# Fused decoder layer: next rows' statistics moved a turn ahead in the attention stage, a last expert unit of three tiles

## The diff under test

In the first stage, a turn now takes the statistics (mean and variance, on VectorE) of group n + 1 instead of n, and normalises the rows of n one by one between the evacuations of Q; their transposes (next_rows) are divided in three parts, placed before the matmul of the kept count, before that of the indices, and after the first kept-query matmuls. They use three PSUM banks, and the fourth holds the score, the kept count and the index columns. The first two turns have an order of their own. The loads of x follow xn_ready as before. In the experts the last unit works three tiles, as at most 2T/128 + 7 = 135 tiles can hold rows, and the vectors of the last norm are loaded after unit 1's tiles.

```diff
@@ -290,6 +290,7 @@
         BANKS = 4
+        FIRST, SECOND = 3, 7
         e_buf = carve(G, KC, P)
@@ -298,6 +299,10 @@
             return ps[side * BANKS + b % BANKS][:, 0:D]
+
+        def rows_bank(b):
+
+            return bank(0, 1 + b % (BANKS - 1))
@@ -449,8 +454,10 @@
                         pool.tensor_tensor(heads(c1), q, per_head(mean_q), ALU.subtract).then_inc(centred, 1)
-                    if n is not None:
+                    if k is None and n is not None:
                         inverse_deviation(pool, n, moments_a, eps_a, rstd_a, norm_next)
+                    elif n is not None:
+                        inverse_deviation(pool, n + 1, moments_a, eps_a, rstd_a, norm_next)
                     if k is not None:
@@ -475,6 +482,8 @@
                             .then_inc(deviation_ready, 1)
+                    if f is not None and k is None:
+                        inverse_deviation(pool, n + 1, moments_a, eps_a, rstd_a, norm_next)
                 turn(None, None, 0)
@@ -515,6 +524,16 @@
 
+                def next_rows(n, seqs):
+
+                    for b in seqs:
+                        pe.wait_ge(xn_ready, n * G + (b + 1))
+                        if b >= BANKS - 1:
+                            pe.wait_ge(xnt_ready, n * G + (b - BANKS + 2))
+                        for c in range(KC):
+                            ins = pe.transpose(rows_bank(b)[:, c * P:(c + 1) * P], xn[:, b, c * P:(c + 1) * P], ident[:, :])
+                        ins.then_inc(xnt_psum, 1)
+
                 def kept_queries(b):
@@ -532,6 +551,7 @@
                     if f is not None:
+                        pe.wait_ge(xnt_ready, f * G + G)
                         project_rows(f, 0, xnt_ready, q_ready, q_psum)
@@ -589,22 +609,28 @@
                         pe.transpose(bank(0, 0)[:, 0:P], score, ident[:, :]).then_inc(score_psum, 1)
                     if k is not None:
                         distances(k, range(BANKS, G))
+                    if n is not None:
+                        next_rows(n, range(FIRST))
                     if f is not None:
                         pe.wait_ge(factor_ready, f + 1)
-                        pe.matmul(bank(0, 1)[:, 0:1], first_head[:, :], factor, start=True, stop=True)\
+                        pe.matmul(bank(0, 0)[:, 0:1], first_head[:, :], factor, start=True, stop=True)\
                           .then_inc(keep_psum, 1)
+                    if n is not None:
+                        next_rows(n, range(FIRST, SECOND))
+                    if f is not None:
                         pe.wait_ge(idx_rows_ready, f + 1)
                         for c in range(KC):
-                            ins = pe.matmul(bank(0, 2)[0:HU, c * G:(c + 1) * G], flat_idx[:, c * HU:(c + 1) * HU],
+                            ins = pe.matmul(bank(0, 0)[0:HU, c * G:(c + 1) * G], flat_idx[:, c * HU:(c + 1) * HU],
                                             seq_rows[:, :, 0], start=True, stop=True)
                         ins.then_inc(idx_cols_psum, 1)
                         if k is not None:
                             pe.wait_ge(dist_sq_ready, k * G + (G + FREE))
                         for b in range(BANKS):
                             kept_queries(b)
+                    if n is not None:
+                        next_rows(n, range(SECOND, G))
+                    if f is not None:
                         pe.wait_ge(idx_cols_ready, f + 1)
-                    if n is not None:
-                        transposes(0, n, xn, xn_ready, 0, xnt_ready, xnt_psum)
                 turn(None, None, 0)
                 turn(0, None, 1)
                 with pe.Fori(0, NG - 2) as g:
@@ -678,7 +704,7 @@
                             act.wait_ge(xnt_psum, n * G + (b + 1))
-                            act.activation(xn_t[:, b, :, :].rearrange("p c n -> p (c n)"), bank(0, b), ACT.Copy)\
+                            act.activation(xn_t[:, b, :, :].rearrange("p c n -> p (c n)"), rows_bank(b), ACT.Copy)\
                                .then_inc(xnt_ready, 1)
@@ -756,8 +782,18 @@
                     dve.wait_ge(idx_cols_psum, f + 1)
-                    dve.tensor_copy(idx_cols, bank(0, 2)[0:HU, 0:KC * G].rearrange("p (c g) -> p c g", c=KC))\
+                    dve.tensor_copy(idx_cols, bank(0, 0)[0:HU, 0:KC * G].rearrange("p (c g) -> p c g", c=KC))\
                        .then_inc(idx_cols_ready, 1)
+
+                def statistics(g):
+
+                    dve.wait_ge(x_loaded, g * 32 + 32)
+                    moments_of(dve, g, lambda b: x_in[:, b, :], stats_a, moments_a, norm=norm_next)
+
+                def normalise_row(b):
+
+                    dve.tensor_scalar(xn[:, b, :], x_in[:, b, :], norm_next[1][:, b, 0:1], norm_next[2][:, b:b + 1],
+                                      ALU.subtract, ALU.mult).then_inc(xn_ready, 1)
@@ -770,8 +806,16 @@
                                               ALU.mult).then_inc(qs_ready, 1)
-                    if f is not None:
-                        evacuate(dve, f, q_buf, b_qv_sb[:, 0:D], q_psum, q_ready, range(G))
+                    first_turn = f is not None and k is None
+                    if f is None and k is None:
+                        statistics(n)
+                    if n is not None and not first_turn:
+                        dve.wait_ge(rstd_a, n + 1)
+                    for b in range(G):
+                        if f is not None:
+                            evacuate(dve, f, q_buf, b_qv_sb[:, 0:D], q_psum, q_ready, [b])
+                        if n is not None and not first_turn:
+                            normalise_row(b)
                     if k is not None:
@@ -786,9 +830,10 @@
                         dve.tensor_scalar(mean_q, sum_q, 1.0 / DK, None, ALU.mult).then_inc(mean_q_done, 1)
-                    if n is not None:
-                        dve.wait_ge(x_loaded, n * 32 + 32)
-                        moments_of(dve, n, lambda b: x_in[:, b, :], stats_a, moments_a, norm=norm_next)
+                    if first_turn:
+                        statistics(n)
+                    elif k is not None and n is not None:
+                        statistics(n + 1)
                     if k is not None:
@@ -852,9 +901,8 @@
                         top_queries(f)
-                    if n is not None:
-                        normalise(dve, n, lambda b: x_in[:, b, :], lambda b: xn[:, b, :], rstd_a, xn_ready,
-                                  norm_next)
+                    if first_turn:
+                        statistics(n + 1)
                 turn(None, None, 0)
@@ -1525,6 +1573,13 @@
 
+        TILES = 2 * T // P + EXPERTS - 1
+        assert NS - U < TILES <= NS
+
+        def tiles_of(m):
+
+            return range(TILES - m * U) if isinstance(m, int) and m == NU - 1 else range(U)
+
         def uses(m, j):
@@ -1566,19 +1621,21 @@
                         sp.dma_start(xs[j][:, u, :], slots[bass.ds(addr[u] * P, P), :]).then_inc(xs_in[j][u], 16)
-                sp.dma_start(b_sb, ln_b.partition_broadcast(P)).then_inc(last_scale_in, 16)
-                sp.dma_start(g_sb, ln_g.partition_broadcast(P)).then_inc(last_scale_in, 16)
+                    if isinstance(m, int) and m == 1:
+                        sp.dma_start(b_sb, ln_b.partition_broadcast(P)).then_inc(last_scale_in, 16)
+                        sp.dma_start(g_sb, ln_g.partition_broadcast(P)).then_inc(last_scale_in, 16)
                 units(sp, unit)
                 sp.wait_ge(held_biased, 2)
                 for j in range(2):
                     for u in range(U):
-                        sp.wait_ge(y_out[j][u], 16 * (NU // 2 + (NU % 2 and j == 0)))
+                        given = sum(m % 2 == j and u in tiles_of(m) for m in range(NU))
+                        sp.wait_ge(y_out[j][u], 16 * given)
 
             @block.gpsimd
             def _(pool):
                 def scatter(m, j, before):
 
-                    for u in range(U):
+                    for u in tiles_of(m):
                         pool.wait_ge(y_ready, m * U + (u + 1))
                         apart(pool)
...
-                    for u in range(U):
+                    for u in tiles_of(m):
...
```

More of the change, by code:

```diff
@@ L747, in top_queries @@
                     dve.wait_ge(keep_psum, f + 1)
-                    after(step(dve.tensor_scalar(kept, iota_small[:, :], bank(0, 1)[:, 0:1], None, ALU.is_lt)))
+                    after(step(dve.tensor_scalar(kept, iota_small[:, :], bank(0, 0)[:, 0:1], None, ALU.is_lt)))
                     after(indices)
@@ L1597, in unit @@
                     pool.tensor_copy(gate_now[j], xs[j][:, :, D]).then_inc(meta_ready, 1)
-                    pool.wait_ge(m_mom_done, m * U + U)
+                    pool.wait_ge(m_mom_done, m * U + len(tiles_of(m)))
                     apart(pool)
@@ L1710, in outputs @@
                 def outputs(m, j, before):
-                    dve.wait_ge(xb_ready, m * U + U)
-                    for u in range(U):
```

(2 more changed lines are left out.)

## What the kernel has to compute

```python
x = x + attn(layernorm(x))                  # x: (64, 128, 256)
x = x + align(ctx, layernorm(x))            # distances, DTW path, scatter-add
x = x + moe(layernorm(x))

def attn(x):                                # per sequence of 128 rows, 16 heads of 16
    Q, K, V = x @ wq.T + bq, x @ wk.T + bk, x @ wv.T + bv
    q_scores = 0.5 * l2(Q) + 0.3 * entropy(softmax(Q)) + 0.2 * var(Q)
    factor = clip(round(std(q_scores) / (mean(q_scores) + 1e-6) * 10), 3, 10)
    u = factor[:, 0, 0]
    top_idx = top_k(q_scores, 10)
    out = softmax(Q[top_idx] @ K.T / 4) @ V * (arange(10) < u)
    return full(out at top_idx, else 0) @ wo.T + bo

def moe(x):                                 # 8 experts, 2 for each of 8192 rows
    topw, topi = top_k(softmax(x @ gate_w), 2); topw /= sum(topw)
    h = gelu(ln(x @ w1[e] + b1[e]) * g1[e] + be1[e])
    y = sum over the two experts of topw * (h @ w2[e] + b2[e])
    return ln(y + x) * ln_g + ln_b
```

## The kernel as it stood

| what | us |
|---|---|
| median of 3 runs | 1538.09 |
| the profiled execution, its time | 1536.03 |
| its span in the trace | 1534.3 |
| PE busy over the span | 1272.9 (83%) |
| DVE busy over the span | 1179.7 (77%) |
| ACT busy, POOL busy | 729.7, 660.8 |
| one turn of the loop (DVE L830 at 230.56 and again at 291.07) | 60.51 |
| in it, statistics of 8 sequences (L357, L361) | 2.70 and 0.62 |
| end of the expert stage: last group of up matmuls starts, last down group ends | 1405.28, 1431.58 |

### Profiler output for the unedited kernel

How to read it: one execution, slowest core, us unless ns; L and a number is a source line. 1 busy time by engine, 2 the same in 40 slices (tenths; PEclk the granted TensorE clock), 3 DMA queues, 4 the chain that set the end, 5 groups by cost and what they waited for, 6 DMA issues and landing times. The chain is left out here.

```text
span 1534.3 us, 27075 instructions
## 1 busy us (share of the span) xinstructions
PE 1272.9 (83%) x6776; PEld 1000.7 (65%) x6777; DVE 1179.7 (77%) x3145; ACT 729.7 (48%) x1881; POOL 660.8 (43%) x682
## 2 busy tenths in 40 slices
PE   4699999999999679146663499999999999999682
PEld 4588888888988668045552266767767767767431
DVE  4798987987977379757775299878878878878297
ACT  2385765766766545125541144434434434444343
POOL 4554653564555010016777246344344344344224
PEclk9799999999999889566665699999999999999896
DMA  3304134043043138467754212212122122121596
GB/s 93 98 14 151 30 121 150 0 150 127 24 151 124 42 87 300 154 213 236 258 191 130 79 45 67 66 64 70 57 68 69 55 66 67 55 66 42 196 409 228
DMA packets 130504, 176.88 MB, mean 115 GB/s; under 512 B 11788, under 2 KB 109840, under 8 KB 128144
## 3 DMA queue, kind: packets, MB, share of 16 engines
q1 hardware_dynamic: 117776, 142.53, 28.8%
q0 software_dynamic: 12672, 33.71, 5.8%
HBM read 114.05 MB, written 63.19 MB: 116 GB/s over the span
## 5 line engine op out<-in xcount | busy, mean ns | idle before, releaser
L1652 PE MATMUL bank<-arena 128*128 x1088 | 240.9, 380 | 1.0 <-ACT arena L1683 0.5
L1630 PE MATMUL bank<-arena 128*128 x544 | 240.8, 596 | 0.1
L1584 POOL DMA_INDIRECT pair_out_scratch<-arena x136 | 144.2, 1060 | 197.5 <-ACT arena L1690 165.0
L1652 PEld LDWEIGHTS bank<-arena 128*128 128x128 f32 x1088 | 204.5, 190 | 27.8 <-issue 1.9
L1727 DVE TENSOR_TENSOR arena<-bank,arena 128x512 f32<-128x512 f32 x136 | 93.9, 691 | 115.7 <-PE bank L1630 115.7
L1630 PEld LDWEIGHTS bank<-arena 128*128 128x128 f32 x544 | 104.1, 192 | 116.7 <-issue 115.1
L1271 POOL DMA_INDIRECT slots_scratch<-arena x128 | 123.9, 968 | 79.1 <-issue 72.7
L1700 ACT ACTIVATE arena<-arena 128x512 f32<-128x512 f32 x136 | 85.8, 631 | 145.0 <-DVE arena L1748 141.7
L1683 ACT ACTIVATE arena<-bank 128x512 f32<-128x512 f32 x136 | 70.1, 602 | 158.1 <-PE bank L1642 158.1
L504 PE MATMUL bank<-arena 128*128 128x256 f32 x512 | 116.0, 386 | 5.0 <-DVE arena L392 5.0
L504 PEld LDWEIGHTS bank<-arena 128*128 128x128 f32 x512 | 98.6, 194 | 18.5 <-issue 5.3
(11 more groups left out here) (285 smaller groups left out, 2883.0 us busy)
## 6 DMA issues: line engine op xcount, KB each, us to landing
arena<-slots_scratch SPq DMA_DIRECT2D x136, 129.0 KB, 2.1
arena<-x_dram SPq DMA_DIRECT2D x34, 512.0 KB, 4.6
arena<-ctx_rows_dram SPq DMA_DIRECT2D x32, 512.0 KB, 7.2
arena<-pair_out_scratch SPq DMA_DIRECT2D x32, 512.0 KB, 15.5
x_scratch<-arena SPq DMA_DIRECT2D x14, 1024.0 KB, 6.7
arena<-x_scratch SPq DMA_DIRECT2D x28, 512.0 KB, 15.2
arena<-ctx_cols_dram SPq DMA_DIRECT2D x16, 512.0 KB, 9.3
arena<-w_dram SPq DMA_DIRECT2D x16, 512.0 KB, 9.7
```

What stands on the lines that cost most here:

```text
L1584: pool.indirect_dma_start(out=pair_out[:, :], out_offset=bass.IndirectOffsetOnAxis(ap=dest_now[j][:, u:u + 1], axis=0), in_=y[j][:, u, :], ...
L1630: ins = pe.matmul(ps[u][:, :], xs_t[:, u, c, :], pick(w1_sb, e[u])[:, :, c, :].rearrange("p e n -> p (e n)"), start=(c == 0), stop=(c == K ...
L1652: ins = pe.matmul(ps[4 + u][:, 0:D], h_t[:, u, c, :], pick(w2_sb, e[u])[:, :, c, :].rearrange("p e n -> p (e n)"), start=(c == 0), stop=(c ...
```

## Expected

The prediction took VectorE to pace the first stage and a serial tail to end the experts; 1538.1 - 6.9 (first stage) - 4.2 (tail) - 0.5 (vector loads) = 1526.5 us, range 1519 to 1534 in 8 cases of 10.

## On the chip

Change in run time: -0.47%.

The changed kernel takes 1530.05 us (median of 5 runs, 1527.50 to 1536.85) where the kernel before takes 1538.09; the ratio is 0.9953, with a 95% interval of 0.9940 to 0.9967. The profiled execution took 1527.50 us (span 1525.7), that of before 1536.03 (span 1534.3). Both profiled executions are quicker than the medians, by 2.6 and 2.1 us.

What follows compares the result with a forecast made beforehand.

Steps and rivals of the forecast that it cites:

- the first stage: Moving statistics a turn ahead and normalisations between Q's evacuations was to shorten this VectorE-paced stage by 6.9 us.
- the other two terms: Experts: the last unit's dropped empty tile, about 4.2 us, and the later load of the last norm's vectors, perhaps 0.5 us.
- The tail of the experts: Last expert unit without its empty fourth tile: 1.8 us up, 1.8 us down matmuls plus VectorE's share, serial, about 4.2 us.
- The vectors' loads: Start of the experts: loading the last norm's vectors later frees the first tiles' loads by perhaps 0.5 us.
- The loop turn: First stage's loop: 2.89 us of normalisations leave, 0.3, 0.45, 0.2 and 0.2 come back; net 1.7 us, six times 10 us.
- a late keep matmul: In each loop turn, three rows' transposes ahead of the kept-count matmul make it start about 0.45 us late.
- The first turns: End of the first turn: statistics run once more, in the open, costing 3.3 us with the aggregates.
- The late load: Strongest way to end slower: x lands some 3 us late in each of six turns, 1544.5 us; slower overall given 0.05.

## Afterwards

### Why the prediction held in its sum and missed in its parts

The forecast was 1526.5 us with a range of 1519 to 1534, and 1530.05 was measured. It is in the range, but the way there was other than said: the forecast gave the first stage 6.9 us of a gain of 11.6, and the first stage gives nothing. That the total still lies in the range is owed to its width, and is in part luck: with nothing from the first stage and the other two terms as forecast, the sum would be 1538.1 - 4.7 = 1533.4 us, just inside. The later loads then gave more than their term.

**The main cause of the gain is in the experts.** With the three-tile unit alone the kernel took 1532.66 us, with the later vector loads alone 1536.25, both against 1539.02; with the first stage's part alone it took 1539.72 against 1539.20 for the kernel before in that comparison. The ratios, 0.9964, 0.9985 and 1.0006, add up to 0.9955, and the whole change measured 0.9953.

**The tail of the experts: right.** The forecast took 1.8 us of up matmuls, 1.8 of down matmuls and a little for VectorE, 4.2 us. With the tile taken out alone, the last down matmuls started 2.5 us sooner and took 1.7 us less, and the last scatter came at 1429.2 us instead of 1433.4.

**The vectors' loads: right in kind, too small.** 0.5 us was forecast for loading the last norm's two vectors after unit 1's tiles and not ahead of the first tile. In the changed kernel the first expert transposes came 2.1 us after the stage's first DMA issue, not 5.3, and 2.4 us of the gain lasted. Alone it measured 2.8 us in the median and 0.8 us in its trace, where the first transposes were 2.7 us sooner, but 1.9 us of that went again: 1.0 us because the transposes then ran tile by tile as the tiles came, and 0.9 us because the first unit's up matmuls had a granted clock of 0.74 and not 0.81. In the changed kernel these matmuls had 0.84.

**The loop turn: right in its sum.** The eight normalisations of a turn were to vanish in the 0.44 us for which VectorE waits for TensorE between the evacuations of Q, for 1.7 us a turn. Measured were 1.7 to 2.0 us in five of the six intervals (60.3 us to 58.5 on average) and 2.5 in the sixth, behind which no rows are normalised. What is given back was sized right in sum and not in its parts: 0.85 us was forecast, over half of it for a late keep matmul, and VectorE's waits grew by 0.17 us for the kept count, 0.34 us for the index columns and 0.32 us for the selection's first bank, 0.83 together. With the same normalisations in one block behind the evacuations, the three quickest of ten runs took 1542.1 to 1543.1 us against 1530.05, so it is the interleaving that hides them.

**The first turns: this step failed.** The forecast said that they cost one more set of statistics (mean and variance of eight sequences, on VectorE), 3.3 us. They cost 8.2 (the loop's first scale reciprocal at 118.18 us instead of 109.96). The two traces divide 8.0 of it, up to the first evacuation of Q in the second turn (71.49 to 79.50 us), so:

- 1.5 us: TensorE now starts the first projection of Q only when all eight rows are copied, as their banks are shared out otherwise; the first evacuation comes at 25.10 us instead of 23.84, and the last one of V 1.5 us late.
- 2.2 us: the eight normalisations now stand ahead of the score and take 3.56 us from the start of the first to the next operation; 1.3 us of that comes back, because the operation behind them took 0.28 us and not 1.59.
- 0.7 us: eight transposes at half clock (1.94 us) hold up the index matmuls.
- 0.5 us: the extra statistics, 3.25 us, in the place where the normalisations stood, 2.8 us.
- 3.1 us: from the start of the selection to the first evacuation of Q it takes 10.3 us instead of 7.2, since TensorE has 0.50 of its clock from 65 to 77.7 us and beyond, up to 79.0.

VectorE's added work, the second and the fourth item, comes to 2.7 us, near the 3.3 of the forecast. What failed is that it stood for the whole: the forecast had no term for the wait for all eight rows, for the transposes ahead of the index matmuls, or for the clock of what waits behind the statistics, 5.3 us together.

The last of these is tested: with ten idle transposes (of a constant; nobody reads their results) in TensorE's 2.7 us of waiting and six ahead of it, the selection matmuls took 3.80 us and not 7.12, and the loop began 3.6 us sooner. The other four are read from the traces and were not run apart. The Trainium skill, TensorE: Matmul & The Clock Gate, "What's actually happening", has the gate the same way round: the slow clock is the default, and activity releases it. By that rule, the trace agrees in direction: 2.98 us of work in 5.70 left the clock at 0.50, and 4.73 in 5.00 were followed by 0.87 and 1.00. But here the release was slow: TensorE had no pause from 69.6 us on and ran at 0.50 until 79.0.

**The hand-over: not in the forecast.** Between the loop's last reciprocal and the last routing scatter the changed kernel loses 1.5 us, 1.0 of it before the path stage's first scan (26.5 us to 27.4). TensorE's granted clock over the last turn's remainder and the empty time behind it, about 62 us, was 0.81 and not 0.86. That this costs the microsecond was not tested.

**The late load: did not happen.** The strongest way to end slower was the load of x landing 3 us late in each turn. It is issued at 262.02 us and the statistics start at 272.19 without a wait, 10 us later; half a megabyte landed in 5.4 us in that stretch (median).

In microseconds of the traces, forecast and found: first turns -3.3 and -8.2, loop +10.2 and +11.9, hand-over 0 and -1.5, vectors +0.5 and +2.4, tail +4.2 and +4.0; sum +11.6 and +8.6.

What stays open: the first stage's part is 0.7 us behind in its profile and 0.5 us in its median, but its runs spread over 6.0 us, those of the kernel before beside it over 2.3. Its three longest runs (1541.58 to 1542.54 us) had a mean granted clock of 0.901 to 0.902, its three shortest (1536.54 to 1536.75) of 0.903 to 0.904. Turns at a lower clock, like the one found in the kernel with idle transposes (3.3 us), would make such a spread; no trace of one of its three longest runs was kept to show them.

### What to carry to other kernels

A software pipeline's extra work in its first turn is not paid at its own length: it stands in the open, and what waits behind it may be an engine whose clock falls while it waits. When work is moved ahead a turn, price the first turn row by row as carefully as the loop: here the turns of the loop won 11.9 us and the first ones gave 8.2 back. And where several independent parts go into one change, run them apart: the small one at the end of the experts was the one that counted.

### What the runs showed of the hardware

TensorE's clock fell in the middle of work, without a long wait ahead of it. In the run with idle transposes in the first turn, the largest wait of TensorE shown from 81.7 us to the selection at 129.68 is 0.53 us; the granted clock was 1.00 from 70.7 us up to there and 0.61 from there to 136 us. What it did in the 4.6 us before was short work: transposes, matmuls of one, eight and 160 columns. The changed kernel has the same stream of instructions there, with waits of 0.16 and 0.53 us, kept 1.00 and took 3.80 us for the selection. With the normalisations in a block, five turns of the traced run had this fall, 3.4 us each, and the runs split into two groups whose medians are 18 us apart, at mean granted clocks of 0.901 to 0.902 and 0.890 to 0.892. The Trainium skill, TensorE: Matmul & The Clock Gate, "A second HAM failure mode: psum-queue depth-cycling", tells of a kernel whose short idle times between groups of matmuls make the clock swing. By that rule, the traces agree only in kind: the waits near the fall are short, 0.17 and 0.53 us, but the changed kernel has the like of them without a fall, so they alone do not decide it.

So the same stream of instructions had the fall in one trace, where it ran 3.6 us earlier, and not in the other, and that cost 3.3 us. Whether the shift in time decides it, no run here tells.
